# ScalarE's order at the start of the key stage: the first softmax exponentials ahead of the third context's rounding

**Profile.** How to read it: one execution, slowest core, us unless ns; L and a number is a source line. 1 busy time by engine, 2 the same in 40 slices (tenths; PEclk the granted TensorE clock), 3 DMA queues, 4 the chain that set the end, 5 groups by cost and what they waited for, 6 DMA issues and landing times. The chain is left out here.

```text
span 1289.0 us, 25547 instructions
## 1 busy us (share of the span) xinstructions
PE 1229.4 (95%) x8066; PEld 984.6 (76%) x8066; DVE 993.4 (77%) x2649; ACT 817.8 (63%) x1691; POOL 781.8 (61%) x607
## 2 busy tenths in 40 slices
PE   6999987899999999999999999879999997899998
PEld 5777766799999999999999998667888785444444
DVE  6556656877777777787787777499999997888885
ACT  5533236877787787787777776335555555566665
POOL 5223457988888888888888886045555454344342
PEclk9999988999999999999999999989999999999999
DMA  7526785444444444444444444341111110000000
GB/s 269 206 90 213 261 256 157 149 142 140 142 149 140 143 144 147 140 141 150 140 143 148 140 146 162 139 143 50 50 49 49 57 42 1 9 25 24 24 16 34
DMA packets 110472, 153.77 MB, mean 119 GB/s; under 512 B 8912, under 2 KB 83024, under 8 KB 107344
## 3 DMA queue, kind: packets, MB, share of 16 engines
q1 hardware_dynamic: 110416, 153.05, 37.3%
HBM read 119.46 MB, written 33.55 MB: 119 GB/s over the span
## 5 line engine op out<-in xcount | busy, mean ns | idle before, releaser
L1242 PE MATMUL ps<-wvo,yt 128*128 128x512 f32 x768 | 214.8, 405 | 2.0 <-DVE yt L996 2.0
L923 POOL TENSOR_TENSOR stage<-stage,rinv 128x1024 f32<-128x1024 f32 x64 | 121.3, 1896 | 96.0 <-ACT stage L1098 88.8
L1090 ACT ACTIVATE stage<-stage,nb 128x257 f32<-128x257 f32 x256 | 127.6, 501 | 72.8 <-DVE nb L1010 72.8
L1242 PEld LDWEIGHTS ps<-wvo,yt 128*128 128x128 f32 x768 | 131.5, 188 | 21.2 <-DVE yt L996 2.7
L1690 PE MATMUL s_ps<-self_wqkv,s_xnt 128*128 128x512 f32 x576 | 144.0, 404 | 3.1 <-ACT s_xnt L1604 1.8
L912 POOL TENSOR_TENSOR queries_or_context<-cx,queries_or_context 128x1028 fp32r<-128x1028 f32 x63 | 138.6, 2200 | 3.5 <-ACT queries_or_context L1085 3.5
L1690 PEld LDWEIGHTS s_ps<-self_wqkv,s_xnt 128*128 128x128 f32 x576 | 107.4, 191 | 30.2 <-ACT self_wqkv L1661 1.8
L1199 PE MATMUL ps<-kvt,latents_or_queries 128*128 128x256 f32 x768 | 125.0, 286 | 2.2 <-POOL latents_or_queries L212 2.2
L1199 PEld LDWEIGHTS ps<-kvt,latents_or_queries 128*128 128x128 f32 x768 | 110.3, 192 | 7.8 <-POOL latents_or_queries L212 2.7
L1838 POOL TENSOR_TENSOR f_hq<-f_h,negmagic 128x2048 bf16<-128x2048 f32 x15 | 54.0, 3601 | 96.8 <-ACT f_h L1939 96.8
L1010 DVE CUSTOM_DVE_ANT_0 stage<-ps,stage 128x256 f32<-128x256 f32 x256 | 109.4, 481 | 0.9 <-issue 0.9
(11 more groups left out here) (230 smaller groups left out, 3155.6 us busy)
## 6 DMA issues: line engine op xcount, KB each, us to landing
cx<-in_ctxT SPq DMA_DIRECT2D x64, 514.0 KB, 4.3
qn_d<-stage SPq DMA_DIRECT2D x8, 2048.0 KB, 6.7
stage<-qn_d SPq DMA_DIRECT2D x126, 128.0 KB, 2.1
stage<-qr_d SPq DMA_DIRECT2D x126, 128.0 KB, 2.8
stage<-in_Wffn SPq DMA_DIRECT2D x64, 192.0 KB, 2.9
stage<-in_Wffn SPq DMA_DIRECT2D x16, 768.0 KB, 4.7
qr_d<-ln_buf SPq DMA_DIRECT2D x32, 256.0 KB, 4.4
ln_buf<-in_x SPq DMA_DIRECT2D x16, 256.0 KB, 6.5
```

Source lines behind the costliest of these rows:

```text
L923: pool.tensor_tensor(pr[:, u, :, 0:LM], pr[:, u, :, 0:LM], rinv[:, u, :].rearrange("p (a b) -> p a b", b=1).to_broadcast([P, 4, LM]), ALU. ...
L1090: last = act.activation(pr[:, u, g, :], pr[:, u, g, :], ACT.Exp, bias=nb[:, u, g:g + 1], scale=-1.0, accum_out=rsum[:, u, g:g + 1])
L1242: last = pe.matmul(CB, yt[:, ty, b, k, :], wvo[:, a, head(k), :], start=(k + i == 0), stop=(k == H - 1 and i == 2))
```

**Old kernel.**

| what | before |
|---|---|
| median of three runs | 1290.92 us |
| profiled execution: its own time / its span | 1290.79 us / 1289.0 us |
| TensorE busy, share of the span | 1229.4 us, 95% |
| TensorE weight loads busy | 984.6 us, 76% |
| VectorE busy | 993.4 us, 77% |
| ScalarE busy | 817.8 us, 63% |
| GpSimd busy | 781.8 us, 61% |
| mean granted TensorE clock | 0.985 |

**Reference program.**

```python
kv_c = kv @ W_kvc                                   # 257 x 128 latent keys for each of 64 contexts
q_c = q @ W_dq
q_nope = (q_c @ W_uq).reshape(b, lq, H, HD)...      # 16 heads
q_rope = _rope((q_c @ W_qr)...); k_rope = _rope(kv_c @ W_kr)
scores = (q_nope . k_nope + q_rope . k_rope) * scale
good = (k_ids <= qs) & (k_ids >= qs - LOOKBACK)
attn = softmax(where(good, scores, NEG))
out = (attn @ v).reshape(b, lq, H * HD) @ W_o
...
x = x + xattn(layernorm(x), ctx_2048, itok)
x = x + self_attention(layernorm(x))
x = x + ffn(layernorm(x))
```

**Patch.** The call that rounds context 2 (the third) leaves the end of round 0 and comes in round 1, right behind `exps(0)`. Arguments, semaphores and the number of instructions are the same; all other rounds are untouched.

```diff
                         loads = 64 * p + 16 * ((s + 1) // 2) + 16
                         if one:
                             exps(n - 1, 1 - u)
+                        if isinstance(p, int) and n == 1:
+                            context_high(2, 32, 0)
                         if isinstance(p, int) and n == 3:
                             for i in range(2):
                                 act.wait_ge(qr_out[i], 64 * (TILES // 4))
...
-                        if not (lastp and s >= 6):
+                        if not (lastp and s >= 6) and not (isinstance(p, int) and n == 0):
                             context_high(n + 2, 64 * p + 16 * ((s + 2) // 2) + 16, s % 2)
```

**After the run.** The edit hardly moved the run time (-0.2%).

| what | before | after |
|---|---|---|
| median of 20 runs | 1289.74 us | 1287.51 us |
| lowest and highest | 1287.45 to 1292.23 us | 1285.55 to 1289.06 us |
| ratio, 95% interval | | 0.998 (0.9973 to 0.9986) |
| profiled execution: its own time / its span | 1290.79 / 1289.0 us | 1288.05 / 1286.3 us |
| mean granted TensorE clock, profiled execution | 0.985 | 0.987 |

The kernel is 2.2 us faster, which is 0.17%; by the ratio's interval it is between 1.8 and 3.5 us. A later comparison of the two gave 1290.25 us (15 runs) and 1287.55 us (11 runs) with the ratio 0.9981 (0.9971 to 0.999).

The account below looks back on a forecast made before the run. The prediction took TensorE to set the pace in the key stage, itself held at the start by a chain through ScalarE and VectorE. 1290.9 - 2.85 - 1.9 = 1286.2 us, 8 times in 10 between 1283.4 and 1289.8.

Parts of the forecast that it names:

- The path: Key stage, round 1: exponentials fill ScalarE's load wait, rotary keys start at about 199.0 us, TensorE's scores at about 201.85.
- first term: Key stage, round 1: VectorE's rotary keys start earlier, once TensorE's matmuls end, for a gain of 2.85 us.
- The step that failed: the clock: After TensorE's round 1 pause, cut to 1.8 us, the granted clock probably stays up: 32 matmuls need 3.8 us, gaining 1.9.
- The lead lasts: Behind the key stage's start every engine's list moves forward together, so the gain was expected to last to the end.
- The way to a slower end: Next queries and contexts reached before their loads land, waits swallow the lead, a new clock fall adds 5 us: 1296 us.
- The likeliest case: Whole kernel: faster by over 0.3%, given a chance of 0.55.
- the second likeliest: Whole kernel: time within 0.3% of before, chance 0.41; 1288 us if the clock falls all the same.

**Why the prediction was right in its direction and too large in its size.**

**Main cause.** The kernel is 2.2 us faster (1289.74 to 1287.51) because in round 1 the exponentials no longer stand behind the wait for the third context's load and behind its rounding, so that TensorE's scores of that round start earlier: 17.27 and 17.48 us after the stage's first matmul in two traces of the changed kernel, 20.18 and 18.99 in two of the old. With the granted clock held at full speed in both orders, by idle transposes in TensorE's pause, the two kernels were 2.0 us apart, at the scores (19.63 and 17.61) and still at the next round (23.63 and 21.60). In the old order the transposes ended 0.2 us too late for the scores, so 1.8 us of this is the order's. Whole runs say the same: of the runs with a mean clock of 0.987 in one comparison, 8 of the old kernel had a median of 1289.37 us and 8 of the new one 1287.64. In two other comparisons it was 1289.62 us for 15 runs of the old kernel and 1287.59 for 14 of the new. The granted clock adds the smaller part: 27 of the old kernel's 50 runs with a clock on record had a mean clock below 0.987 and took some 1.4 us longer than the others, and only 3 of the new kernel's 31 did, which makes about 0.6 us, an estimate from these shares.

**The path, forecast and found.** The forecast said that the maxima of round 0 were ready while ScalarE idled for the load, that VectorE waited with its reciprocal for the exponentials behind it, and that VectorE's rotary keys could start as soon as TensorE's matmuls end. All of this happened: VectorE's rotary keys are released by TensorE in the new trace, and the scores came 2.91 us earlier where 2.85 had been worked out. With only the reciprocal moved behind the rotary keys in the old kernel, the way from the load to the scores became 1.42 us shorter (5.91 to 4.49); the rest runs through ScalarE's own list. With the wait alone put back ahead of the exponentials, the scores were at 19.86 us again; from the end of that wait to the scores it took 4.95 us instead of 5.91, so that the rounding itself is behind them is worth 0.96 us. The Trainium skill, page "PSUM — Partial Sum Buffer", section "Engine vs sequencer instructions", says that the queues of ScalarE and VectorE are strictly first in, first out. These traces agree: the reciprocal waited 3.32 us and kept behind it rotary keys whose matmuls had ended 3 us before.

**The size of this first term.** 2.85 us was right for the trace it was read from (it was counted from the start of the reciprocal; the rotary keys themselves started at 201.94, which makes 2.94) and too much for a typical run. The old kernel's scores follow the load by 5.91 us in both its traces, and the load does not keep its place: in the five traces where ScalarE waits for it, it came between 13.08 and 14.91 us into the stage. The trace that the forecast was read from had one of the later ones (14.27). The mean of the five is 13.84; 13.84 + 5.91 = 19.75 us, less the 17.4 of the new kernel, is about 2.3 us, an estimate from these few traces.

**The step that failed: the clock.** The forecast gave the granted clock 1.9 us more, as a pause of 1.8 us would end before the clock falls. For a clock that holds the price was even set too low: the 32 matmuls behind the pause took 5.72 us, and with the pause filled 3.36 us, not 3.8. But the clock need not hold. In the first trace after, the pause was 1.75 us and the clock fell all the same, when TensorE had been back at work for over a microsecond; it was low for 3.4 us instead of 6.8, and 0.93 us was gained. In the second trace it did not fall there, and the round was 2.37 us shorter than in the first trace of the old kernel; but it fell under the last output product of the stage, which took 12.77 us instead of 11.22, and 1.55 us was lost there. The same was seen in the new order with the pause filled by idle transposes, which gained nothing in the time (1287.77 us). In the old order with the pause filled the clock held in round 1 and the last output product still took 11.18 us; so that a clock which holds early brings on a fall later is not shown. And the old kernel had a low stretch of 3.4 us, not 6.8, in its second trace, where the load came earlier and TensorE's pause was 3.11 us instead of 4.65. So the term is no fixed sum: between two traces of the old kernel and two of the new it is anything from 0.06 us (5.50 to 5.44) to 2.37 (6.37 to 4.00), and in one of the new ones 1.55 us was lost again later. The Trainium skill, page "TensorE: Matmul & The Clock Gate", section "What's actually happening", says that the gate watches activity on a schedule of its own that does not start with the kernel, so that one and the same kernel differs from run to run. By that rule, two traces of one kernel may differ in it; they do here, with 0 and 3.4 us at the low clock behind the same pause, and a forecast from one trace should have taken the term at less than its full size.

**The lead lasts.** The forecast had it kept to the end. In the first pair it was 3.84 us at round 2, 4.02 at the end of the key stage and 3.75 at the end of the span; loads, GpSimd and later stages took almost nothing. In the second pair, where the old kernel's load came early, it was 1.51 us at the scores, 3.01 at round 2 and, behind the fall under the last output product, 1.20 at the end of the key stage. The way to a slower end, ScalarE waiting for the next loads, cost one wait of 0.17 us for the fourth context in the first trace of the new kernel and none in the second.

**The sum.** The forecast gain was 2.85 + 1.9 = 4.75 us, to 1286.2 us; measured were a gain of 2.2 us, less than half, and 1287.51 us. The time missed by only 1.3 us because the forecast counted down from 1290.92 us, the median of three runs, and 20 runs of the old kernel gave 1289.74: that the two errors partly cancel is luck. What the runs show in place of the sum is about 2 us of order (2.3 by the mean place of the load, 1.7 and 2.0 between runs with the same mean clock) and some 0.6 us of clock. The likeliest case (faster by over 0.3%) did not come; the gain of 0.17% is within the 0.3% that was the second likeliest. How the low stretches are shared over all runs was seen only through the mean clock of each run, not from where they lay.

**What to carry to other kernels.**

Where an in-order engine waits for a load ahead of work that others already wait for, put that work first; take the idle time plus that of the work in between as the most that can be gained (here 2.79 + 1.05 = 3.84 us, of which 2.91 came, as TensorE's matmuls then held VectorE), and look where the waiting engine's list holds back work that needs nothing of it. A wait for a load has a price that moves with the load: before it is counted in full, ask whether the trace shows an early or a late one. A gain that hangs on the granted clock should be taken at a fraction, since in these traces the clock fell behind one short pause and not behind the next, and at times elsewhere instead.

**What the runs showed of the hardware that was not expected.**

- In the five traces whose clock fell in round 1 it fell 3.1 to 3.6 us after TensorE's pause had begun: inside a pause of 4.65 us, and 1.4 us behind the end of a pause of 1.75 us. A second trace of the same kernel with a pause of 1.76 us had no fall there. It stayed low for 6.8 us behind the two longest pauses (4.65 and 4.21 us) and for 3.4 us behind the three others (3.11, 2.33 and 1.75 us).
- Idle transposes kept the clock up: with 36 of them in the pause it stayed at full speed in round 1, and the next rotary matmuls came 4.00 us after the scores instead of 6.37.
- The clock can fall where nothing around it has changed: in the two traces of the new order whose clock held in round 1, it fell under the last output product, with the same idle times in front of it (0.24 and 1.56 us) as in the trace where it did not fall. In the old order with the pause filled it held in both places. Windows of the changed kernel's second trace, columns as before:

```profile
808.00:810.00 2.00, 1.05 (x3) 0.86 (x4) 1.77 (x6) 0.11 (x1) 0.00 (x0) 0.79 0.95 279
810.00:812.00 2.00, 2.00 (x7) 1.52 (x6) 0.83 (x4) 0.00 (x0) 0.56 (x1) 0.50 0.96 360
812.00:814.00 2.00, 2.00 (x9) 1.64 (x8) 0.00 (x0) 0.00 (x0) 0.00 (x0) 0.86 0.04 16
```

- The key stage started between 182.40 and 185.51 us in eight traces whose query stages are the same; that spread alone is larger than the gain. It goes with the clock too: in the five traces that start the stage at 184.33 us or later the granted clock between 30 and 40 us was 0.83, in the three that start it at 183.23 or earlier it was 1.00.
